# Eight PSUM banks with a home for every tile, five engine orders written anew, and six zero matmuls in place of nineteen

## The chip, the cores and the metric

The kernel runs on the 8 cores of one Trainium2 chip, each core doing one row of a batch of eight. There is no traffic between cores. The metric is the device time in microseconds (us) of the slowest core; lower is better. A core has five engines that run their own instruction lists and meet only at semaphores: TensorE (PE in the profile; PEld is its weight load), VectorE (DVE), ScalarE (ACT), GpSimd (POOL) and SyncE (SP), which here issues nearly all DMAs. TensorE writes only into PSUM, eight banks of 128 partitions by 512 fp32 numbers; here each bank is one tensor.

## The reference

Two transformer layers on `x` (512 tokens by 256 features in each batch row) with a context of 64 rows. Each attention adds to `x`, and so does each feed-forward part:

```python
x = x + _L0_xattn_ref(_layernorm(x), ctx_1024, wq, wk, wv, wo, rel_bias)   # 16 heads of 16, relative bias
x = x + _L0_ffn_ref(_layernorm(x), router_w, router_b, expert_w, expert_b) # 8 experts, top 1, gated
x = x + _L1_xattn_ref(_layernorm(x), ctx_1024, ctx_1024, Wq, bq, Wk, bk, Wv, bv, Wo, bo)
x = x + _L1_ffn_ref(_layernorm(x), fast_b, w_fc, w_proj, u, v, gate)

# _L0_ffn_ref: all experts' products, one chosen by argmax, times its probability
out_all = jnp.einsum('th,ehd->ted', xt, expert_w) + expert_b[None, :, :]
e_out = jnp.take_along_axis(out_all, idx[:, None, None], axis=1)[:, 0, :]
# _L1_ffn_ref: weights rounded to -1, 0, 1 with a scale for each row, hidden width 1024
h = _bitlinear(x, w_fc) + gate * (x @ v.T @ fast_b.T @ u.T)
return _bitlinear(jnp.maximum(h, 0.0) ** 2, w_proj)
```

## The kernel before

The 512 tokens are two **chunks** of 256, called c = 0 and c = 1, each of two tiles of 128 tokens. The work of each engine is cut into **pieces** with short names, and `PROGRAMS` holds for each engine the order of its pieces, written out by hand as `name/chunk`. An engine goes strictly by its list: a piece that waits holds up all pieces behind it. The same name on two engines is the same step: PE computes into PSUM, ACT or DVE read it out. The names in this text:

- Attention of layer l (0 or 1): `x0`, `x2` transposes of the normalised tokens; `q` the queries; `ka`, `va` keys and values (once); `m` scores for the row maxima, reduced by DVE; `t` the maxima transposed; `s` the scores, four bank-sized products, read out by ACT with Exp into `prob`; `w` the sums of the probabilities and `d` their transpose, inverted by DVE and spread by ACT; `v` the weighted values; `r` the inverses transposed, multiplied by DVE into `att`; `o` the output product, added to `x` by DVE with the statistics of the next layer norm. `n1a` is the rest of those statistics and POOL's inverse root, `n1b` the normalising (likewise n0, n2, n3). Chunk 1 of layer 0 also adds a relative bias from `bmax` (in `m0/1`) and `bst` (in `s0/1`), both made by the chip: `bl` computes lines, stores them to HBM, and the DMAs `bm` and `bt` load them back spread out.
- Experts: `x1` transposes, which ACT and DVE split into a high and a low half (`xh`, `xl`); `g` the router; `ea0` to `ea3` and `eb0` to `eb3` the products, each one token tile with two experts in one bank by six matmuls; `h` and `b` the one-hot rows and the chosen bias. Experts 0 to 3 are read out by ACT (`e0`, `e1`) and added up by POOL; 4 to 7 are added by DVE (`e2`, `e3`), after `b`, which waits for POOL. `we0` to `we3` split the expert weights; `es`, `et` sum their absolute values; `a0`, `g0`, `f0` (and `a1`, `g1`, `f1`) find the scales.
- Last part: `st` row sums of the ternary weights on ACT; `yf`, `yg`, `yw`, `yx` rounding; `tf`, `tg`, `tw`, `tx` the ternary weights, with transposes on PE; `sa`, `ub`, `tu`, `l` the side branch; `c0` to `c3` the hidden layer, by PE, then ACT (Relu and Square), POOL (squares) and DVE (low half); `pa`, `pb`, `ya`, `yb` the output product; `sr` its scales.
- `lx`, `lc`, `lq0`, `le`, ... on SP load x, the context, the weights; `le` is the expert weight of 2 MB.

**Banks.** Every piece has a fixed bank: all transposes `tp`, most attention steps and scales `at`, queries and half of the outputs `pj`, keys, values and weighted values `nd`, and the ring `r0` to `r3` for the maxima, scores, experts and hidden layer. Two semaphores belong to a bank: `ready` (PE wrote) and `freed` (the reader is done). `use()` counts from PE's list how often the bank was used before, and PE waits for that count before it writes.

**Zero matmuls.** `keep_warm` issues matmuls of zeros, 128x512, ahead of a piece; `WARM` says how many. The piece `sr` (`out_scales`) does not call it, so that its entry of 18 issues nothing.

## Time and profile before

| | before |
|---|---|
| median of 3 runs, all cores | 144.71 us (142.86 to 146.25) |
| profiled execution, its own time | 140.9 us |
| its span on the slowest core (core 3) | 139.1 us (134.9 to 139.1 over the cores) |
| busy on core 3: PE, DVE, ACT, POOL | 104.7, 87.3, 70.6, 49.7 us |

The profile shows one execution. The span of a core runs from its first to its last instruction; the execution's time is 1.8 us longer than the longest span. Busy time of PE overlaps itself, since matmuls are pipelined and their ends modelled. "idle before <-releaser" in a row is the time that the engine stood still ahead of that row and whose event ended it.

### The profile page before, as it was taken

The page shows a single profiled execution, that of the slowest core. Times are in us where ns is not written, and L with a number is a line of the kernel's source. Part 1 is how long each engine was busy: PE and PEld are TensorE (multiplying, and loading weights), DVE is VectorE, ACT ScalarE, POOL GpSimd, SP SyncE. Part 2 cuts the span into 40 slices and gives each one's busy share as a digit, 9 for nine tenths or more (in the row PEclk, how much of TensorE's full clock was granted, in tenths as well). Part 3 has the DMA queues.
Part 4 walks back from the last instruction along what each step waited for, and adds up shares of the span by engine and source line. Part 5 has one row for each costly group of instructions (what it writes and reads, how often), then busy time and mean ns, then how long its engine had stood idle before and what let it go on. Part 6 is the DMA issues. An engine that isn't in the chain of part 4 may idle for free. (4 is left out here: it accounts for less than half of the span.)

```text
span 139.1 us, 2263 instructions; the slowest of 8 cores (134.9 to 139.1 us)
## 1 busy us (share of the span) xinstructions
PE 104.7 (75%) x786; PEld 64.9 (47%) x786; DVE 87.3 (63%) x226; ACT 70.6 (51%) x144; POOL 49.7 (36%) x70
## 2 busy tenths in 40 slices
PE   0034886875897869899959988476797886999980
PEld 0014564333445535544324445154446376988860
DVE  0234828493745837639698969959634777353973
ACT  3110478997261077158906316137827535799620
POOL 8220700000000694029604995400094101278930
PEclk9999999999559999999999999999999999999998
DMA  2999995799900000000000000000000000000022
GB/s 43 256 309 325 322 324 113 201 287 188 166 21 0 0 0 5 0 0 0 0 0 5 0 0 0 5 0 0 5 0 0 5 0 0 0 5 0 0 75 75
DMA packets 8478, 9.50 MB, mean 68 GB/s; under 512 B 6124, under 2 KB 7060, under 8 KB 8084
## 3 DMA queue, kind: packets, MB, share of 16 engines
q1 hardware_dynamic: 8276, 9.11, 24.3%
q10 hardware_dynamic: 192, 0.26, 0.9%
q8 instruction: 6, 0.10, 0.3%
q14 instruction: 4, 0.03, 0.1%
HBM read 8.82 MB, written 0.55 MB: 67 GB/s over the span
## 5 line engine op out<-in xcount | busy, mean ns | idle before, releaser
L442 POOL TENSOR_TENSOR rstd<-ve,neghalf 128x2 f32<-128x2 f32 x8 | 6.8, 852 | 61.8 <-DVE ve L833 61.8
L1072 PE MATMUL ps_r<-ewh,xh 128*128 128x512 f16 x32 | 12.2, 381 | 1.6 <-DVE x L948 1.6
L1072 PE MATMUL ps_r<-ewh,xl 128*128 128x512 f16 x32 | 12.1, 379 | 0.0
L1072 PE MATMUL ps_r<-ewl,xh 128*128 128x512 f16 x32 | 12.1, 379 | 0.0
L840 DVE TENSOR_SCALAR xn<-x,mv,rstd 128x256 f32<-128x256 f32 x16 | 9.7, 646 | 2.8 <-POOL rstd L442 2.6
L574 ACT ACTIVATE prob<-ps_r 128x512 f32<-128x512 f32 x16 | 8.3, 606 | 5.9 <-PE ps_r L1206 5.9
L870 DVE TENSOR_REDUCE mx<-ps_r 128x8 bf16<-128x512 f32 x16 | 9.9, 682 | 2.1 <-PE ps_r L1072 2.1
L520 POOL TENSOR_TENSOR ew_s<-prob 128x512 f32<-128x512 f32 x7 | 8.6, 1232 | 4.8 <-ACT prob L689 4.7
L545 ACT ACTIVATE xT<-ps_tp 128x512 f32<-128x512 f32 x4 | 2.4, 596 | 14.6 <-PE ps_tp L1129 14.6
L1030 DVE TENSOR_TENSOR ewl<-ew_s,ewh 128x512 f16<-128x512 f32 x8 | 6.8, 868 | 3.7 <-POOL ew_s L520 3.6
L1129 PE MATMUL ps_tp<-con_s,xn 128*128 128x128 f32 x32 | 5.7, 299 | 4.5 <-DVE xn L840 4.5
L1400 PE MATMUL ps_r<-xh,tfc 128*128 128x256 f16 x32 | 7.9, 273 | 0.0
L1401 PE MATMUL ps_r<-xl,tfc 128*128 128x256 f16 x32 | 7.9, 273 | 0.0
L689 ACT ACTIVATE prob<-ps_r,cs 128x256 f32<-128x256 f32 x16 | 6.6, 466 | 1.1 <-PE ps_r L1404 1.1
L1103 PE MATMUL ps_at<-ohb,relp 32*48 32x224 bf16 x1 | 0.3, 348 | 8.6 <-DVE relp L729 8.6
L1129 PEld LDWEIGHTS ps_tp<-con_s,xn 128*128 128x128 f32 x32 | 3.9, 150 | 6.3 <-issue 5.4
L948 DVE SCALAR_TENSOR_TENSOR x<-ps_r,gse,x 128x256 f32<-128x256 f32 x16 | 6.6, 476 | 0.3
L827 DVE BATCH_NORM_STATS2 st<-x 128x6 f32<-128x256 f32 x8 | 3.0, 417 | 5.0 <-DMA x<-x 4.7
L1235 PE MATMUL ps_at<-prob,con_s 128*32 128x256 f32 x64 | 5.1, 447 | 1.0 <-ACT mT L566 0.7
L847 DVE TENSOR_TENSOR xl<-ps_tp,xh 128x512 f16<-128x512 f32 x4 | 2.8, 690 | 4.7 <-ACT xh L547 4.7
L1072 PEld LDWEIGHTS ps_r<-ewh,xh 128*128 128x128 f16 x32 | 3.1, 97 | 5.5 <-DVE x L948 2.1
L1072 PE MATMUL ps_pj<-wvo_s,att 128*128 128x256 f32 x16 | 4.4, 398 | 1.5 <-issue 1.0
(224 smaller groups left out, 290.0 us busy)
## 6 DMA issues: line engine op xcount, KB each, us to landing
ew_s<-ew SPq DMA_DIRECT2D x1, 2048.0 KB, 13.3
wp_s<-wp SPq DMA_DIRECT2D x1, 1024.0 KB, 10.3
wfc_s<-wfc SPq DMA_DIRECT2D x1, 1024.0 KB, 12.2
wvo_s<-wvo SPq DMA_DIRECT2D x2, 512.0 KB, 7.1
bst<-bias_lines SPq DMA_DIRECT2D x2, 480.0 KB, 11.4
x<-x SPq DMA_DIRECT2D x2, 256.0 KB, 6.0
wkq_s<-wkq SPq DMA_DIRECT2D x1, 512.0 KB, 9.4
out<-x SPq DMA_DIRECT2D x4, 128.0 KB, 1.7
```

What stands on the lines that cost most here:

```text
L442: pool.tensor_tensor(rstd[n][:, tiles(c)], ve[n][:, tiles(c)], neghalf[:, tiles(c)], ALU.pow).then_inc(ln_rstd[n], 1)
L520: pool.tensor_tensor(sq[:, ms, cols(c)], relu[:, ms, cols(c)], relu[:, ms, cols(c)], ALU.mult).then_inc(sq_ready[j][c], 1)
L574: act.activation(prob[l][:].rearrange("p (m j) t -> p j m t", m=KT)[:, j, :, cols(c)], bank[b_][:].rearrange("p (m t) -> p m t", m=KT), AC ...
L689: ins = act.activation(relu[:, m, cols(c)], bank[RING[j]][:, h * W:(h + 1) * W], ACT.Relu, scale=cs[:, m:m + 1])
L840: dve.tensor_scalar(xn[n][:, i], xs[n][:, i], mv[n][:, i, 0:1], rstd[n][:, i:i + 1], ALU.subtract, ALU.mult).then_inc(xn_ready[n], 1)
L870: dve.tensor_reduce(mx[l][:, first_tile(c) + i].rearrange("p (j r) -> p j r", j=PJ)[:, :, 2 * m:2 * m + 2], bank[b_][:].rearrange("p (j h ...
L948: return dve.scalar_tensor_tensor(xs[2][:, i], bank[b_][:, h * D:(h + 1) * D], gse[:, i, e:e + 1], xs[2][:, i], ALU.mult, ALU.add)
L1030: dve.tensor_tensor(rl[:, ms, cols(c)], sq[:, ms, cols(c)], rh[:, ms, cols(c)], ALU.subtract).then_inc(rl_ready[j][c], 1)
L1072: last = pe.matmul(dst, lhsT, rhs, start=n == 0, stop=n == len(terms) - 1)
L1129: last = pe.transpose(bank["tp"][:, k * W + ii * P:k * W + (ii + 1) * P], xn[n][:, first_tile(c) + ii, k * P:(k + 1) * P], ident)
L1400: pe.matmul(dst, tfc[:, k, ms], xh[3][:, k, cols(c)], start=k == 0, stop=False)
L1401: pe.matmul(dst, tfc[:, k, ms], xl[3][:, k, cols(c)], start=False, stop=False)
```

## The change

Every PSUM tile gets a home of its own. `HOMES` names the bank of each piece and chunk (for `m`, `s`, `o`, `tf` and `tw`, which need several tiles, one after another with +), and all eight banks serve all kinds of tiles. `place()` gives a tile's bank, its two semaphores and its turn, counted from PE's list as `use()` did. A piece whose reader is waited for is asked for by that place. The five orders are new. `WARM` has six zero matmuls in place of the 19 that the kernel before issues. No computing instruction is added or taken away otherwise, and the sizes of all products, read-outs and loads are the same. In PE's and the other engines' pieces every `bank["at"]`, `ready["at"]`, `use("at", ...)` and the like becomes the field of a place; one such piece is shown last.

```diff
 RING = ["r0", "r1", "r2", "r3"]
-WARM = {"eb2/0": 1, "f0/0": 1, "ka0/0": 1, "ka1/0": 1, "m0/1": 5, "q0/0": 2, "r1/1": 1, "sr/0": 18, "t1/1": 5,
-        "w0/1": 2}
+WARM = {"f0/0": 5, "ka0/0": 1}
 BANKS = ["tp", "at", "pj", "nd"] + RING
-TILE_BANKS = ["pj", "nd"]
+RESULTS = ("ya", "yb")
 SQUARE_ON_DVE = {(3, 1)}
-USES = {
-    "tp": dict(x0=1, x1=1, x2=1, x3=1, h=1, tf=2, tw=2, tu=1),
-    "at": dict(t0=1, t1=1, w0=1, w1=1, d0=1, d1=1, r0=1, r1=1, l=1, bl=1,
-               **{f"{k}{g}": 1 for k in "gf" for g in range(2)}, sa=1, sr=1),
-    "pj": dict(q0=1, q1=1, o0=1, o1=1, g=1, b=1, ya=1),
-    "nd": dict(v0=1, v1=1, o0=1, o1=1, ka0=1, ka1=1, va0=1, va1=1, yb=1),
-}
-for _j, _bank in enumerate(RING):
-    USES[_bank] = dict(m0=1, m1=1, s0=1, s1=1,
-                       **{f"e{'ab'[_j % 2]}{ep}": 1 for ep in range(4) if ep % 2 == _j // 2}, **{f"c{_j}": 1})
+HOMES = {name: tuple(text.split("+")) for name, text in {
+    "b/0": "at", "b/1": "r0", "bl": "r1", "c0/0": "r1", "c0/1": "r3", "c1": "at", "c2/0": "r2", "c2/1": "r1",
+    "c3/0": "pj", "c3/1": "nd", "d0/0": "nd", "d0/1": "pj", "d1/0": "r2", "d1/1": "r0", "ea0/0": "pj", "ea0/1":
+    "r3", "ea1/0": "r3", "ea1/1": "r1", "ea2/0": "r0", "ea2/1": "tp", "ea3/0": "pj", "ea3/1": "at", "eb0/0": "at",
+    "eb0/1": "tp", "eb1/0": "tp", "eb1/1": "at", "eb2": "nd", "eb3/0": "r1", "eb3/1": "r3", "f0": "at", "f1": "pj",
+    "g/0": "r3", "g/1": "pj", "g0": "nd", "g1": "pj", "h/0": "r2", "h/1": "nd", "ka0": "nd", "ka1": "at", "l/0":
+    "r3", "l/1": "nd", "m0/0": "r2+r1+tp+r2", "m0/1": "tp+r3+r0+nd", "m1/0": "tp+r3+r0+r1", "m1/1": "pj+r1+r0+nd",
+    "o0/0": "nd+r3", "o0/1": "r0+r2", "o1/0": "r0+nd", "o1/1": "r1+at", "q0/0": "r1", "q0/1": "pj", "q1/0": "r3",
+    "q1/1": "tp", "r0/0": "r1", "r0/1": "r3", "r1/0": "r2", "r1/1": "at", "s0/0": "r1+pj+tp+at", "s0/1":
+    "r0+r3+at+r2", "s1/0": "r0+nd+r2+r3", "s1/1": "nd+r0+at+tp", "sa": "r3", "sr": "pj", "t0/0": "at", "t0/1": "tp",
+    "t1": "r2", "tf": "r0+nd", "tu": "r1", "tw": "r3+r0", "v0/0": "r1", "v0/1": "r0", "v1/0": "r1", "v1/1": "tp",
+    "va0": "nd", "va1": "pj", "w0/0": "nd", "w0/1": "tp", "w1/0": "at", "w1/1": "r2", "x0/0": "at", "x0/1": "pj",
+    "x1/0": "pj", "x1/1": "r1", "x2/0": "r2", "x2/1": "r1", "x3": "tp", "ya/0": "at", "ya/1": "pj", "yb/0": "tp",
+    "yb/1": "at",
+}.items()}
...
 PROGRAMS = {
     "sp": """
-        lx/0 lc/0 lq0/0 lx/1 lk0/0 le/0 bl/0 lp/0 lr/0 lf/0 bm/0 lv0/0 lv1/0 lk1/0 ls/0 bt/0 lb/0 ya/0 yb/0 ya/1 yb/1
+        lx/0 lx/1 lq0/0 le/0 lk0/0 lc/0 ls/0 bl/0 lp/0 lf/0 bm/0 lv0/0 bt/0 lk1/0 lr/0 lv1/0 lb/0 ya/0 yb/0 ya/1 yb/1
     """,
     "pool": """
-        n0a/0 n0a/1 kb0/0 n1a/0 eb/0 n1a/1 e0/0 e1/0 n2a/0 e0/1 e1/1 n2b/0 kb1/0 n2b/1 n2a/1 ub/0 n3a/0 n3a/1 c0/0 c1/0
-        c2/0 c0/1 c3/0 c1/1 c2/1 yb/0 ya/0
+        n0a/0 n0a/1 kb0/0 eb/0 n1a/0 n1a/1 e0/0 e1/0 e0/1 e1/1 n2a/0 kb1/0 n2a/1 ub/0 n2b/0 n3a/0 n2b/1 n3a/1 c0/0 c1/0
+        c2/0 c3/0 c0/1 c1/1 c2/1 yb/0 ya/0
     """,
     "act": """
-        k0/0 bl/0 x0/0 es/0 q0/0 x0/1 et/0 q0/1 st/0 t0/0 we0/0 s0/0 we1/0 w0/0 we2/0 d0/0 v0/0 t0/1 s0/1 x1/0 w0/1
-        we3/0 d0/1 g/0 v0/1 h/0 e0/0 x1/1 e1/0 yf/0 g/1 yg/0 e0/1 e1/1 h/1 x2/0 yw/0 q1/0 x2/1 q1/1 t1/0 yx/0 tf/0 s1/0
-        t1/1 w1/0 d1/0 v1/0 s1/1 w1/1 tu/0 d1/1 v1/1 x3/0 l/0 tw/0 x3/1 c0/0 c1/0 l/1 c2/0 c0/1 c3/0 c1/1 c2/1 c3/1
+        k0/0 bl/0 x0/0 x0/1 es/0 et/0 q0/0 q0/1 st/0 t0/0 we0/0 s0/0 we1/0 w0/0 t0/1 v0/0 we2/0 d0/0 s0/1 yf/0 w0/1 d0/1
+        v0/1 x1/0 yw/0 we3/0 g/0 e0/0 x1/1 e1/0 h/0 yg/0 g/1 e0/1 e1/1 h/1 x2/0 tf/0 q1/0 x2/1 t1/0 q1/1 s1/0 yx/0 w1/0
+        t1/1 v1/0 d1/0 s1/1 tu/0 w1/1 d1/1 v1/1 x3/0 tw/0 l/0 c0/0 x3/1 c1/0 l/1 c2/0 c3/0 c0/1 c1/1 c2/1 c3/1
     """,
     "dve": """
-        n0a/0 k0/0 ka0/0 n0a/1 n0b/0 n0b/1 q0/0 m0/0 a0/0 g0/0 f0/0 m0/1 st/0 va0/0 q0/1 sa/0 we0/0 ka1/0 d0/0 we1/0
-        r0/0 o0/0 n1a/0 we2/0 n1b/0 x1/0 d0/1 g/0 r0/1 o0/1 n1a/1 n1b/1 x1/1 a1/0 we3/0 g/1 b/0 e2/0 e3/0 n2a/0 tf/0
-        n2b/0 tg/0 b/1 e2/1 e3/1 n2a/1 q1/0 n2b/1 m1/0 g1/0 m1/1 q1/1 f1/0 va1/0 d1/0 tw/0 r1/0 o1/0 n3a/0 d1/1 n3b/0
-        r1/1 tx/0 x3/0 o1/1 l/0 n3a/1 n3b/1 x3/1 sr/0 c0/0 l/1 c1/0 c2/0 c3/0 c0/1 ya/0 yb/0 c1/1 c2/1 c3/1 ya/1 yb/1
+        n0a/0 k0/0 n0a/1 n0b/0 n0b/1 sa/0 ka0/0 a0/0 q0/0 g0/0 m0/0 q0/1 f0/0 m0/1 st/0 a1/0 va0/0 we0/0 d0/0 we1/0
+        we2/0 g1/0 r0/0 o0/0 n1a/0 d0/1 ka1/0 n1b/0 r0/1 x1/0 o0/1 n1a/1 g/0 n1b/1 we3/0 x1/1 tf/0 g/1 b/0 tg/0 e2/0
+        e3/0 n2a/0 b/1 e2/1 n2b/0 e3/1 n2a/1 va1/0 n2b/1 q1/0 m1/0 f1/0 m1/1 q1/1 d1/0 tw/0 r1/0 tx/0 o1/0 n3a/0 d1/1
+        n3b/0 r1/1 sr/0 x3/0 o1/1 l/0 n3a/1 n3b/1 x3/1 l/1 c0/0 c1/0 c2/0 c3/0 c0/1 yb/0 c1/1 c2/1 ya/0 c3/1 ya/1 yb/1
     """,
     "pe": """
-        bl/0 ka0/0 x0/0 q0/0 x0/1 m0/0 q0/1 g0/0 f0/0 t0/0 m0/1 va0/0 s0/0 sa/0 ka1/0 w0/0 d0/0 v0/0 r0/0 t0/1 o0/0 s0/1
-        x1/0 w0/1 d0/1 g/0 v0/1 r0/1 ea0/0 o0/1 h/0 eb1/0 eb0/0 x1/1 ea1/0 g/1 ea2/0 eb2/0 b/0 eb3/0 ea3/0 ea0/1 eb0/1
-        ea1/1 h/1 eb1/1 ea2/1 eb2/1 b/1 ea3/1 eb3/1 x2/0 q1/0 va1/0 m1/0 x2/1 q1/1 g1/0 t1/0 m1/1 tf/0 s1/0 f1/0 t1/1
-        w1/0 s1/1 d1/0 v1/0 r1/0 tu/0 o1/0 w1/1 d1/1 v1/1 r1/1 x3/0 o1/1 l/0 tw/0 sr/0 c0/0 x3/1 c1/0 c2/0 l/1 c3/0 c0/1
-        c1/1 c2/1 pa/0 pb/0 ya/0 yb/0 c3/1 pb/1 pa/1 ya/1 yb/1
+        bl/0 x0/0 x0/1 q0/0 sa/0 ka0/0 q0/1 g0/0 m0/0 f0/0 t0/0 m0/1 s0/0 va0/0 t0/1 g1/0 w0/0 v0/0 d0/0 s0/1 r0/0 o0/0
+        w0/1 ka1/0 d0/1 v0/1 r0/1 x1/0 o0/1 g/0 ea0/0 eb0/0 ea1/0 eb1/0 x1/1 eb2/0 h/0 g/1 ea2/0 b/0 ea0/1 ea3/0 eb0/1
+        ea1/1 eb1/1 eb3/0 h/1 ea2/1 b/1 eb2/1 ea3/1 eb3/1 tf/0 x2/0 va1/0 q1/0 x2/1 m1/0 q1/1 f1/0 t1/0 s1/0 m1/1 sr/0
+        w1/0 t1/1 v1/0 d1/0 s1/1 r1/0 tu/0 o1/0 w1/1 v1/1 d1/1 tw/0 r1/1 x3/0 o1/1 l/0 c0/0 c1/0 x3/1 c2/0 l/1 c3/0 c0/1
+        c1/1 pb/0 c2/1 c3/1 yb/0 pa/0 ya/0 pa/1 pb/1 ya/1 yb/1
     """,
 }
 ORDERS = {e: [(w.split("/")[0], int(w.split("/")[1])) for w in text.split()] for e, text in PROGRAMS.items()}
 
 
-def use(bank, name, c, k=0):
+def homes(name, c):
+    return HOMES.get(f"{name}/{c}", HOMES.get(name, ()))
+
+
+def turn(name, c, i=0):
 
     at = ORDERS["pe"].index((name, c))
-    return sum(USES[bank].get(n, 0) for n, _ in ORDERS["pe"][:at]) + k
+    own = homes(name, c)
+    return 1 + own[:i].count(own[i]) + sum(homes(n, k).count(own[i]) for n, k in ORDERS["pe"][:at])
 
...
+@dataclass
+class Place:
+
+    psum: object
+    ready: object
+    freed: object
+    turn: int
...
+        def place(name, c, i=0):
+
+            b_ = homes(name, c)[i]
+            return Place(bank[b_], ready[b_], freed[b_], turn(name, c, i))
...
-            def free(b_, name, c, k=0):
-
-                wait(pe, freed[b_], use(b_, name, c, k))
-
-            def keep_warm(b_, name, c):
+            def free(name, c, i=0):
+
+                at = place(name, c, i)
+                wait(pe, at.freed, at.turn - 1)
+
+            def keep_warm(name, c):
 
                 for _ in range(WARM.get(f"{name}/{c}", 0)):
-                    pe.matmul(bank[b_][:], idle[:, 0:P], idle[:, P:], start=True, stop=True)
+                    pe.matmul(place(name, c).psum[:], idle[:, 0:P], idle[:, P:], start=True, stop=True)
...
-                    b_ = RING[j]
-                    free(b_, f"c{j}", c)
-                    keep_warm(b_, f"c{j}", c)
+                    at = place(f"c{j}", c)
+                    free(f"c{j}", c)
+                    keep_warm(f"c{j}", c)
                     if c == 0:
-                        pe.wait_ge(freed["tp"], use("tp", "tf", 0, KT))
-                        pe.wait_ge(freed["tp"], use("tp", "tu", 0, 1))
+                        for k in range(KT):
+                            pe.wait_ge(place("tf", 0, k).freed, place("tf", 0, k).turn)
+                        pe.wait_ge(place("tu", 0).freed, place("tu", 0).turn)
                     for h in range(2):
                         m = 2 * j + h
```

## Rows read from the trace of the kernel before

**Rows 1.** The page's head, and the granted clock in its 40 slices, in tenths.
```profile
span 139.1 us, 2263 instructions; the slowest of 8 cores (134.9 to 139.1 us)
...
PEclk9999999999559999999999999999999999999998
```
**Rows 2.** Span and mean granted TensorE clock of two cores.
```profile
core 3: 139.1 us, clock 0.971
...
core 5: 134.9 us, clock 1.000
```
**Rows 3.** Windows of core 3: length, busy times, granted clock, DMA share, GB/s.
```profile
35.00:42.00 7.00, 6.38 (x45) 2.95 (x44) 3.73 (x10) 3.07 (x5) 0.00 (x0) 0.53 0.53 86
...
54.30:82.70 28.40, 25.92 (x134) 11.86 (x133) 21.65 (x52) 12.50 (x32) 14.14 (x11) 1.00 0.00 1
```
**Rows 4.** SP's timeline and the landing of `bst`: start, length of the issue.
```profile
25.71 3.16 SPq L405 DMA_DIRECT2D bst<-bias_lines  x2
...
DMA to landing us min/median/max: 10.4/11.4/12.4
```
**Rows 5.** ACT's timeline: the expert sums `es`, then `t0/0` behind the row sums `st`.
```profile
16.42 1.91 ACT L609 ACTIVATE ewl<-ew_s 128x2048 f16<-128x2048 f32 x1 [0.15 <-DMA ew_s<-ew]
...
30.18 0.38 ACT L566 ACTIVATE mT<-ps_at 128x256 bf16<-128x256 bf16 x1
...
32.33 2.07 ACT L574 ACTIVATE prob<-ps_r 128x512 f32<-128x512 f32 x4 [0.73 <-PE ps_r L1206]
```
**Rows 6.** PE's timeline, layer 0 attention: m0/1, s0/0, sa, w0/0, o0/0, s0/1, x1/0.
```profile
26.99 0.38 PE L1072 MATMUL ps_r<-kb,qb 128*128 128x512 bf16 x1 [0.37 <-issue]
...
30.98 0.71 PE L1199 MATMUL ps_r<-q,kd 32*128 32x256 f32 x8 [0.56 <-issue]
...
33.99 0.58 PE L1336 MATMUL ps_at<-vfb_s 16*128 16x16 f32 x4 [1.65 <-DMA vfb_s<-vfb]
...
35.87 1.94 PE L1235 MATMUL ps_at<-prob,con_s 128*32 128x256 f32 x16
...
42.97 1.10 PE L1072 MATMUL ps_pj<-wvo_s,att 128*128 128x256 f32 x4
...
44.86 0.71 PE L1199 MATMUL ps_r<-q,kd 32*128 32x256 f32 x8
...
48.71 0.41 PE L1129 MATMUL ps_tp<-con_s,xn 128*128 128x128 f32 x2 [0.38 <-DVE xn L840]
```
**Rows 7.** PE's timeline: the router g/0, and o0/1.
```profile
52.47 0.17 PE L1072 MATMUL ps_pj<-rwh,xh 128*128 128x8 f16 x1
...
56.36 1.10 PE L1072 MATMUL ps_pj<-wvo_s,att 128*128 128x256 f32 x4 [0.56 <-issue]
```
**Rows 8.** PE's timeline: first and last of 18 expert matmuls in a row, then x2/1.
```profile
71.33 0.39 PE L1072 MATMUL ps_r<-ewh,xh 128*128 128x512 f16 x1 [1.58 <-DVE x L948]
...
75.01 0.38 PE L1072 MATMUL ps_r<-ewh,xl 128*128 128x512 f16 x1
...
89.25 0.67 PE L1129 MATMUL ps_tp<-con_s,xn 128*128 128x128 f32 x4 [1.31 <-DVE xn L840]
```
**Rows 9.** DVE's timeline: n2b/0 beside POOL's adds, then b/1 and the eight adds e2/1, e3/1.
```profile
76.01 2.68 DVE L840 TENSOR_SCALAR xn<-x,mv,rstd 128x256 f32<-128x256 f32 x2
...
81.93 0.88 DVE L938 SCALAR_TENSOR_TENSOR x<-ps_pj,gt,x 128x256 f32<-128x256 f32 x2 [1.23 <-POOL x L469]
82.85 3.40 DVE L948 SCALAR_TENSOR_TENSOR x<-ps_r,gse,x 128x256 f32<-128x256 f32 x8
```
**Rows 10.** PE's timeline, layer 1 attention: the second half of tf, then o1/0.
```profile
96.22 0.62 PE L1346 MATMUL ps_tp<-identb,tfn 128*128 128x128 bf16 x8 [1.11 <-ACT tfc L668]
...
106.11 1.10 PE L1072 MATMUL ps_pj<-wvo_s,att 128*128 128x256 f32 x4 [0.54 <-DVE att L889]
```
**Rows 11.** ACT's timeline: x3/1 just ahead of c0/0.
```profile
119.60 0.60 ACT L547 ACTIVATE xh<-ps_tp 128x512 f16<-128x512 f32 x1 [1.01 <-PE ps_tp L1129]
```
**Rows 12.** DVE's timeline: the last computing instruction of the core.
```profile
136.53 0.42 DVE L1042 TENSOR_TENSOR x<-x 128x256 f32<-128x256 f32 x1
```

470 lines of the change are left out of this document (238 added, 232 removed).

## The prediction

> **What bounds the kernel now.** I read the page first. No engine is full: PE is the busiest, at 104.7 of 139.1 us, and the granted clock in the slices is whole except for two [rows 1]. So the time is a chain that passes from engine to engine, and what counts is which wait ends last in each stretch. Next come the cores: the slowest had a mean clock of 0.971 and took 139.1 us, while a core with no loss of clock took 134.9 [rows 2]. The difference lies in one stretch, 35 to 42 us, where the granted clock was 0.53, so near the lower level of 1.2 GHz [rows 3]. Then I followed PE's timeline, since every stage passes through it, and asked of each gap and of each long piece who was late. Five things stand out.
>
> (a) Up to 31 us ACT sets the pace. The maxima `t0/0` are copied at 30.18, behind `es`, `et` and the row sums `st` on ACT's list [rows 5]; s0/0 follows at 30.98 [rows 6]. The biased maxima m0/1 start at 26.99, as `bmax` lands.
> (b) Between s0/0 and its sums w0/0 (35.87), PE waits for the loads of `sa` (1.65 us) and then does `ka1`, both ahead of w0/0 on its list. The probabilities were ready at 32.33 + 2.07 = 34.4 [rows 5, 6], and the idle PE falls to the low clock: w0/0 takes 1.94 us there [rows 3, 6].
> (c) s0/1, 3.85 us of PE (44.86 to 48.71), stands behind o0/0, and x1/0 behind s0/1 [rows 6]. Chunk 1 starts its attention only then, so that o0/1 falls into the expert stage (2.46 us with its wait) [rows 7].
> (d) The expert stage, 54.3 to 82.7, is PE's: 25.9 of 28.4 us busy [rows 3]. 18 matmuls in a row start 3.68 us apart, 0.216 each, so that the 96 need 20.8 us. One wait of 1.58 us is for a ring bank that DVE frees late [rows 8].
> (e) After PE's last expert product DVE still has nearly all of e2/1 and e3/1 to add (3.40 us from 82.85), as b/1 waited 1.23 us for POOL; x2/1 begins at 89.25 [rows 8, 9].
>
> **The change, part by part.** I follow the new lists with the durations of before. Each step is a checkpoint of the core with the longest span.
>
> *Start.* x0/0 and x0/1 no longer stand behind `ka0` on DVE and PE. This gives nothing by itself, as ACT waits for the expert weights at 16.42 in any case [rows 5]. In the new load order only 0.32 MB fewer lie ahead of them, about 1 us, and q0/1 comes ahead of `st` without a gap. ACT reaches t0/0 at about 28 (bounds 27 to 30.2). `bmax` lands as before, since as many bytes are ahead of it: m0/1 at 27.0, eight matmuls of 0.216, then s0/0 at 28.9 instead of 31.0.
>
> *Sums.* `sa` is now early, `ka1` late. s0/0 takes 1.35 (30.98 to 32.33), the Exp 2.07, so w0/0 at 32.4 instead of 35.9 [rows 5, 6]. The gain so far is 3.5 us, but I don't bank all of it, since s0/1 now stands between d0/0 and r0/0: w0/0, v0/0 and d0/0 to 35.0, s0/1 to 38.8, r0/0, `att` and hand-overs 1.4, o0/0 at 40.2 instead of 42.97 [rows 6]. **Gain 2.8 us.** A new wait sits here: s0/1 needs `bst`, and behind it on PE are r0/0, o0/0 and all that follows. `bst` was issued at 25.71 and landed up to 12.4 us later, at 38.1 [rows 4]. In the new order 1.1 MB of loads go behind it, so I expect it near 35. If it lands at 38.1 as before, o0/0 starts at 43.3.
>
> *Chunk 1 early.* From o0/0 to the router g/0 took 9.5 us (42.97 to 52.47) with s0/1 in it [rows 6, 7]. Now w0/1, ka1, d0/1, v0/1, r0/1, x1/0 and o0/1 stand there, about 8.7 us, paced by DVE and ACT; g/0 at 48.9 and the first expert product at 49.1 instead of 54.3: **5.2 us by here** (2.8 of it from above).
>
> *Experts.* Of the 28.4 us, 2.46 (o0/1), 1.58 (ring wait) and 0.22 (one zero matmul) go. With eight banks I find no tile whose former owner is still held when PE comes: the nearest are h/1, which needs DVE through e2/0, and eb3/0, which needs ACT's e1/1. I allow 0.8 for what I overlook. **3.5 us more**: the last product ends at 74.0 instead of 82.7. DVE must keep up. It was busy 21.65 us in that window [rows 3], so it fits, with little left over.
>
> *Tail of the experts.* POOL now adds for chunk 1 ahead of n2a/0, and e2/1 comes before the last product, so half of the 3.40 is left. The 3.0 us from the end of the adds (86.25) to x2/1 stay [rows 8, 9]; n2b/0 adds 0.7 (an estimate, a quarter of what it took beside POOL). So 5.4 us instead of 6.6: **1.2 us**. POOL held up n2b/0 in the trace: its two instructions took 2.68 us [rows 9]. In the new order n2b/0 lies beside POOL's n2a/0 and kb1.
>
> The Trainium skill, SBUF — State Buffer, section Who interferes with whom, says that a VectorE instruction in a two-port mode and a GpSimd instruction lock each other out for their whole length. The 2.68 us agree. By that rule n2b/0 stays near 2.7, and this part gives 0.8 us less than nothing.
>
> *Layer 1 attention.* From x2/1 to o1/0 16.9 us (89.25 to 106.11). The ternary transposes, with ACT's copy between their halves (a wait of 1.11 us and two halves near 0.55, 2.2 in all), go to the time before x2/0 [rows 8, 10]; m0/1's counterpart m1/0 comes onto the path for 1.0. POOL now does `ub` ahead of n2b/0, whose result o1/0 needs. I find it done about 1 us ahead of need. **1.2 us**, bounds -1 to 3.
>
> *Last part.* From o1/0 to the last instruction 30.8 us (106.11 to 136.95) [rows 10, 12]. ACT's chain of eight hidden pieces starts after a wait of 1.01 us for x3/1 [rows 11]; now c0/0 comes ahead of x3/1, and of the 24 output matmuls at the end eight are left behind c3/1. **1.9 us**.
>
> *Zero matmuls.* 13 fewer at 0.216 us are 2.8 us of PE work, most of it in waits. Nothing beyond the 0.22 is counted; what they may have bought is a rival, below.
>
> **Sum.** 5.2 + 3.5 + 1.2 + 1.2 + 1.9 = 13.0 us. The profiled execution's own time is 140.9 (span 139.1 and 1.8 around it), which becomes 127.9. The median of the runs shown is 3.8 above that execution, so I forecast 144.7 - 13.0 = **131.7 us**. A following of lists by hand counts each wait that I see and none that I don't; without my allowances it would give 16 us.
>
> **Rivals.**
> 1. *The load.* `bst` lands no sooner than before, and PE stands at s0/1 with everything behind it. That takes 3.1 us of the sum and invites a stretch at the low clock, 2 to 3 us more: 137.5. For it: the DMA share was still 0.53 over 35 to 42 us [rows 3]. Against: the order of bytes is really changed.
> 2. *DVE becomes the bound in the experts.* It has the same 21.65 us of work (plus a weight split) in a window that shrinks from 28.4 to 25, and waits inside it for ACT's Exp behind `yg`. Each chunk's chain of small instructions then delays b, e2 and e3. The tail is as before and the expert stage gives half: 144.7 - 9 = 136, or with the layer 1 parts at their low bounds 138.5.
> 3. *The orders swap waits for waits.* All later gains vanish, and only the earlier s0/1 counts, or not even that: 143. For it: chains of six stages, each with its own late piece, as before. Against: (b), (c) and (e) are plain waits on list neighbours.
> 4. *The clock (slower).* 13 zero matmuls fewer leave PE with too little to do in 24 to 27 us and in the layer 1 attention. In the trace the granted clock fell to 0.53 after the stretch in which PE waited 1.65 us for `sa` [rows 6], and one such stretch cost the core 4.2 us against its undisturbed neighbour [rows 2, 3]. The change is slower once more than about three such stretches are added (13 / 4.2), which needs the layer 1 attention (84 to 115 us, whole before [rows 1]) at the low level nearly throughout: 148. The Trainium skill, TensorE: Matmul & The Clock Gate, section What's actually happening, has the low clock as the default that activity releases, and so speaks against taking the zero matmuls away. The trace agrees with its direction in that one stretch.
> 5. *Not what it says.* The 18 zero matmuls of `sr` were never issued, so their removal is nothing; this changes no number.
>
> **Chances.** Forecast (128 to 135) 0.52; rival 1 0.13; rival 2 0.19; rival 3 0.09; rival 4 0.07. Two per cent of 144.7 is 2.9 us, about what a measurement of this kernel can tell from no change. Faster by more: 0.85; within it 0.09; slower by more 0.06. The range reaches from 127 (no allowances, 144.7 - 16, and the lower of the runs) to 141 (both 1 and 2 at once, 144.7 - 4).
>
> **What would show it.** Right: w0/0 at 32 to 33; s0/1 before r0/0 and done by 40; first expert matmul near 49; PE without a gap over 1 us among the experts; the last product at 73 to 75; x2/1 at 79 to 80; o1/0 near 95. Wrong: a wait at s0/1 with the load as its releaser (rival 1), DVE at over nine tenths and PE gaps released by it from 50 to 75 (rival 2), slices at half clock after 42 us (rival 4). I would be most wrong if one list neighbour that I took as early is late in the first 50 us, as all later checkpoints hang on it.

## The result, and the profile after

The changed kernel takes **129.62 us** (median of 4 runs, 128.01 to 129.81) against 144.68 us for the kernel before in the same rounds (4 runs, 142.86 to 146.25). The ratio is 0.9125, with a 95% interval of 0.9009 to 0.9241: 15 us, or 9%. Ratios, here and below, leave out executions in which the cores of one half of the chip took over 1% longer at a lower granted clock, or that lie over 1.5% above the kernel's fastest. The profiled execution of the changed kernel took 129.79 us, with a span of 128.0 us, 11.1 us less than the profiled one of before. The forecast was 131.7 us.

The head of the page, the granted clock in 40 slices, and two cores answer to [rows 1, 2].

```profile
span 128.0 us, 2242 instructions; the slowest of 8 cores (124.6 to 128.0 us)
...
PEclk9999985999995899999999999999999999999999
...
core 1: 126.0 us, clock 0.999
...
core 7: 128.0 us, clock 0.972
```

Two falls of the clock are left on the slowest core, both in the first third. The next fence is PE's timeline of core 7 up to the first expert product, beside [rows 6, 7]: the second queries q0/1, w0/0, s0/1, o0/0, g/0, ea0/0.

```profile
18.81 3.42 PE L1097 MATMUL ps_pj<-xT,wq_s 128*128 128x256 f32 x8
...
33.80 1.07 PE L1260 MATMUL ps_nd<-prob,con_s 128*32 128x256 f32 x16 [0.18 <-ACT prob L595]
...
37.85 0.48 PE L1224 MATMUL ps_r<-q,kd 32*128 32x256 f32 x2 [1.75 <-issue]
...
44.44 1.10 PE L1097 MATMUL ps_nd<-wvo_s,att 128*128 128x256 f32 x4 [0.98 <-DVE att L912]
...
53.14 0.17 PE L1097 MATMUL ps_r<-rwh,xh 128*128 128x8 f16 x1
...
53.45 0.38 PE L1097 MATMUL ps_pj<-ewh,xh 128*128 128x512 f16 x1
```

q0/1 takes 3.42 us, and 1.89 where the clock is whole. ACT cannot start its row sums until then, and copies t0/0 no earlier than 29.43 (ACT's timeline, beside [rows 5]):

```profile
22.26 0.60 ACT L575 ACTIVATE qb<-ps_pj 128x512 bf16<-128x512 f32 x1 [2.79 <-PE ps_pj L1097]
...
29.43 0.38 ACT L586 ACTIVATE mT<-ps_at 128x256 bf16<-128x256 bf16 x1
```

PE stands 1.75 us ahead of s0/1, whose last operand is the bias stack. SP issued it in two halves at 23.36, and the second landed up to 13.5 us later, near 37.6 (beside [rows 4]; the page names no releaser for the wait, "issue" stands there):

```profile
23.36 1.67 SPq L425 DMA_DIRECT2D bst<-bias_lines  x2
...
DMA to landing us min/median/max: 8.7/11.1/13.5
```

Three windows of core 7: q0/1, s0/1, and the experts. Length, busy time of each engine, granted clock, DMA share, GB/s (beside [rows 3]):

```profile
18.00:22.00 4.00, 4.00 (x15) 3.36 (x15) 2.76 (x9) 1.44 (x3) 2.04 (x2) 0.57 0.94 272
38.00:42.50 4.50, 4.50 (x44) 3.21 (x44) 1.28 (x3) 0.00 (x0) 3.22 (x6) 0.62 0.14 56
...
53.45:76.92 23.47, 23.05 (x126) 10.24 (x123) 21.17 (x57) 11.08 (x32) 13.91 (x12) 1.00 0.00 1
```

In the experts PE is busy 23.05 of 23.47 us, DVE 21.17. Of PE's wait of 1.58 us for a ring bank [rows 8], one of 0.41 is left, at h/1. Then the rest of PE's timeline, x2/1 and o1/0 [rows 8, 10], and on DVE n2b/0 and the last instruction [rows 9, 12]:

```profile
71.09 0.28 PE L1327 MATMUL ps_nd<-identb,oh 128*24 128x128 bf16 x2 [0.41 <-DVE x L971]
...
81.91 0.67 PE L1154 MATMUL ps_r<-con_s,xn 128*128 128x128 f32 x4 [0.54 <-DVE xn L863]
...
96.15 1.10 PE L1097 MATMUL ps_r<-wvo_s,att 128*128 128x256 f32 x4 [0.54 <-DVE att L912]
```
```profile
76.59 0.93 DVE L863 TENSOR_SCALAR xn<-x,mv,rstd 128x256 f32<-128x256 f32 x2
...
125.42 0.42 DVE L1066 TENSOR_TENSOR x<-x 128x256 f32<-128x256 f32 x1
```

Gains by stretch, slowest core against slowest core, worked out from these starts and those of [rows 6 to 12]:

| stretch | before | after | gain | forecast |
|---|---|---|---|---|
| start to o0/0 | 42.97 | 44.44 | -1.5 | 2.8 |
| o0/0 to g/0 | 9.5 | 8.7 | 0.8 | 0.8 |
| g/0 to the first expert product | 1.9 | 0.3 | 1.6 | 1.6 |
| first to last expert product, starts | 27.9 | 23.3 | 4.6 | 3.5 |
| last product to x2/1 | 7.0 | 5.2 | 1.8 | 1.2 |
| x2/1 to o1/0 | 16.9 | 14.2 | 2.6 | 1.2 |
| o1/0 to the end | 30.8 | 29.7 | 1.1 | 1.9 |
| sum | 137.0 | 125.8 | 11.1 | 13.0 |

The first stretch went the wrong way, and everything from g/0 on was worth 11.8 us where 9.4 were forecast (sums of the last five rows, by the unrounded starts). So that no single core decides, here are means over the eight cores of each kernel, from the same starts on every core's timeline; the kernels after the second are those of the experiments. Core 3 of the kernel before had a stretch at the low clock in front of its o0/0, and the mean of its cores is 40.5 there, not 42.97: measured from the mean, even the 40.2 of the forecast would have been a gain of 0.3 us at that point.

| kernel | s0/0 | o0/0 | g/0 | experts, first to last start | end |
|---|---|---|---|---|---|
| before | 30.7 | 40.5 | 50.0 | 27.9 | 134.6 |
| after | 30.0 | 42.5 | 51.2 | 23.3 | 123.9 |
| old_then_new | 31.2 | 41.0 | 50.6 | 22.9 | 129.0 |
| new_then_old | 29.9 | 41.2 | 49.9 | 26.4 | 131.7 |
| before_new_warm | 31.6 | 42.2 | 52.5 | 27.7 | 137.2 |
| fill_waits | 28.6 | 41.3 | 50.0 | 23.8 | 123.2 |
| bias_last | 29.4 | 40.4 | 49.1 | 23.9 | 122.5 |
| bias_last_fill | 28.8 | 40.2 | 48.9 | 23.3 | 121.7 |
| squares_dve | 29.3 | 40.8 | 49.5 | 23.7 | 124.5 |
| old_loads_sa_late | 28.8 | 46.3 | 55.0 | 23.3 | 127.7 |

One profiled execution stands behind each row. new_then_old and squares_dve have the same first part as the changed kernel, and their o0/0 differs from its by 1.3 and 1.7 us: differences of that size between two rows tell nothing by themselves. What is steadier is the time from s0/0 to o0/0 and its relation to the load of the bias stack (`bst`), read from every core's timeline:

| kernel | `bst` landed, mean (range) | cores that waited for it at s0/1 | s0/0 to o0/0 | cores at the low clock in 15 to 24 us |
|---|---|---|---|---|
| before | 38.4 (37.2 to 39.5) | 0 | 9.7 | 0 |
| after | 36.1 (34.0 to 37.6) | 5 | 12.4 | 6 |
| new_then_old | 35.2 (33.5 to 36.3) | 3 | 11.3 | 4 |
| squares_dve | 34.8 (33.2 to 36.1) | 4 | 11.5 | 4 |
| fill_waits | 34.9 (34.0 to 36.0) | 0 | 12.7 | 0 |
| bias_last | 35.1 (33.6 to 36.2) | 2 | 11.0 | 5 |
| bias_last_fill | 35.4 (33.1 to 37.2) | 4 | 11.4 | 0 |

"Waited" means that the products started 0.30 us behind the landing, the same on each of these cores (0.05 us in the last two kernels, where the wait stands inside the piece). A core of the changed kernel that doesn't wait and keeps its clock takes 5.8 us from s0/0 to s0/1 and 5.0 from there to o0/0.

The experiments ask what the first stretch is worth, what holds it up, and what the loads, banks and zero matmuls do by themselves.

### The profile page after: what moved, and what is told of

Read it like the earlier page. It is cut to its first block and busy times, and to the rows that moved or that the text cites. A ratio compares the mean times of both kernels' runs of the same rounds, so it can differ in the third digit from the quotient of the medians.

```text
span 128.0 us, 2242 instructions; the slowest of 8 cores (124.6 to 128.0 us)
## 1 busy us (share of the span) xinstructions
PE 100.8 (79%) x773; PEld 65.0 (51%) x773; DVE 87.7 (69%) x226; ACT 70.6 (55%) x144; POOL 46.7 (37%) x70
## 5 line engine op out<-in xcount | busy, mean ns | idle before, releaser
L1054 DVE TENSOR_TENSOR ewl<-ew_s,ewh 128x512 f16<-128x512 f32 x8 | 9.4, 1222 | 0.1
L1224 PE MATMUL ps_r<-q,kd 32*128 32x256 f32 x32 | 5.5, 446 | 4.6 <-ACT mT L586 2.8
L595 ACT ACTIVATE prob<-ps_r 128x512 f32<-128x512 f32 x8 | 4.6, 602 | 6.6 <-PE ps_r L1231 6.6
L472 POOL TENSOR_TENSOR kb<-kraw,con_s 128x512 bf16<-128x512 f32 x4 | 4.1, 1042 | 9.3 <-DVE kd L767 9.3
L518 POOL CAST ebp<-eb_s 24x256 bf16<-24x256 f32 x1 | 0.4, 386 | 16.9 <-DMA eb_s<-eb 16.9
L893 DVE TENSOR_REDUCE mx<-ps_r 128x8 bf16<-128x512 f32 x10 | 6.4, 676 | 0.0
L1097 PE MATMUL ps_r<-wvo_s,att 128*128 128x256 f32 x20 | 5.2, 390 | 1.3 <-issue 0.8
L718 ACT ACTIVATE ewh<-prob 128x512 f16<-128x512 f32 x8 | 5.0, 630 | 0.3
L837 DVE SCALAR_TENSOR_TENSOR ewl<-ew_s,sc,ewh 128x1024 f16<-128x1024 f32 x4 | 4.9, 1256 | 0.0
L630 ACT ACTIVATE ewl<-ew_s 128x2048 f16<-128x2048 f32 x2 | 3.8, 1911 | 1.9 <-DMA ew_s<-ew 1.9
L1097 PEld LDWEIGHTS ps_r<-wvo_s,att 128*128 128x128 f32 x20 | 3.6, 189 | 2.2 <-issue 1.2
L637 ACT ACTIVATE ewh<-ew_s,sc 128x1024 f16<-128x1024 f32 x4 | 4.6, 1147 | 0.0
## 6 DMA issues: line engine op xcount, KB each, us to landing
ew_s<-ew SPq DMA_DIRECT2D x1, 2048.0 KB, 12.7
wfc_s<-wfc SPq DMA_DIRECT2D x1, 1024.0 KB, 12.7
bst<-bias_lines SPq DMA_DIRECT2D x2, 480.0 KB, 11.1
out<-x SPq DMA_DIRECT2D x4, 128.0 KB, 1.7
```

The lines of the kernel that those rows point to most:

```text
L472: pool.tensor_tensor(kb[l][:, m].rearrange("p (h s) -> p h s", s=S), bc(kraw[l][:, m], 1, 2 * PJ), bc(c_s["hmask"], 2, S), ALU.mult).then_ ...
L595: act.activation(prob[l][:].rearrange("p (m j) t -> p j m t", m=KT)[:, j, :, cols(c)], at.psum[:].rearrange("p (m t) -> p m t", m=KT), ACT ...
L637: act.activation(ewh[:, :, EP[ep]], ew_s[:, :, EP[ep]], ACT.Copy, scale=sc[:, G_MOE, C_EW:C_EW + 1]).then_inc(ewh_ready, 1)
L718: act.activation(rh[:, ms, cols(c)], relu[:, ms, cols(c)], ACT.Square).then_inc(rh_ready[j][c], 1)
L837: dve.scalar_tensor_tensor(ewl[:, :, EP[ep]], ew_s[:, :, EP[ep]], sc[:, G_MOE, C_EW:C_EW + 1], ewh[:, :, EP[ep]], ALU.mult, ALU.subtract). ...
L893: dve.tensor_reduce(mx[l][:, first_tile(c) + i].rearrange("p (j r) -> p j r", j=PJ)[:, :, 2 * m:2 * m + 2], at.psum[:].rearrange("p (j h s ...
```

## The experiments

Experiments 1 to 3 ran on one chip with the kernel before among them (142.37 us), 5, 6, 8 and 11 on one (143.92), and 4, 7, 9 and 10 on one (143.90). "End" is the end of the last DVE instruction. The changed kernel itself is in none of these groups, so that its 129.62 us stand on another set of runs than theirs. Where that matters I give the mean span over the eight cores and all executions of a kernel, which is 125.8 us for the changed kernel (125.3 to 126.1 over its four executions).

**1. Half the orders each.** The cut is at ea0/0 on PE, e0/0 on ACT and POOL. The diff gives the rule for one list, not the lines.

```diff
 # old_then_new: loads, lists, banks and zero matmuls of before up to the cut
-PROGRAMS["pe"] = new
+PROGRAMS["pe"] = old[:"ea0/0"] + [pieces left over, in the order of new]
 # new_then_old: the reverse
+PROGRAMS["pe"] = new[:"ea0/0"] + [pieces left over, in the order of old]
```

> All five orders and the homes of before up to the first expert product (g/0 and r0/1 included), from there the new orders and homes; zero matmuls of before in the first part, none after. Theory A, from the checkpoints of the two traces: the first 50 us gave nothing in the end (o0/0 even 1.5 us later), and the experts and what follows gave all. Then this kernel has nearly the whole gain: 130 to 133 us, ratio 0.90 to 0.92. Theory B, the split of my prediction: 5.2 of the gain lie before the experts, and this kernel takes 136 to 138 us, ratio 0.94 to 0.955.

> The other half: the new load order, orders and homes up to the first expert product, from there the order of before on the banks of before. Theory A: 143 to 146 us, ratio 0.99 to 1.01, though o0/1 has left the expert stage and may leave 1 to 2 us there. Theory B: 138.5 to 140.5, ratio 0.96 to 0.97.

Old, then new: 140.08 us median, single times from 134.32 to 146.06, too scattered for a ratio against 142.37 for before, and in neither of the two ranges expected. Its profiled execution took 134.3. New, then old: 137.3 us, 136.5 to 139.55, ratio 0.9889 (0.9689 to 1.009), which is no sure difference; its times lie below both ranges expected in the median, and the interval reaches into both.

The traces tell more. By the means of the table the end is 5.6 us earlier with the new later part, 3.0 with the new first part, and 10.8 with both, 2.2 more than the sum. The mean spans over all executions say 4.6 (132.5 against 137.1) and 2.9 (134.2). With the new first part alone g/0 is no earlier (49.9 against 50.0); what is gained is in the experts (26.4 against 27.9), since o0/1 is done before they start. In old_then_new o0/1 is ahead of them as well, on the path, and the mixture leaves a transpose of layer 1's scales (g1) in PE's way (PE's timeline, core 5):

```profile
52.50 0.27 PE L1096 MATMUL ps_pj<-con_s,am 128*4 128x128 f32 x1 [1.91 <-DVEq L755]
52.62 1.96 PE L1057 MATMUL ps_r<-wvo_s,att 128*128 128x256 f32 x8
54.42 0.38 PE L1057 MATMUL ps_pj<-ewh,xh 128*128 128x512 f16 x1
```

So the pair prices the later part at 4.6 to 5.6 us as it ran, and up to 1.9 more without that wait, and the first part at about 3, of which 1.5 come in the experts.

**2. More banks for the old orders.** Homes can't be exchanged outright: under the other orders PE would wait for a bank whose reader stands behind it. Tried was a part, three tiles moved off the ring and off each other.

```diff
+"t0/1": "tp", "ea0/1": "at", "eb0/1": "nd"   # before: at, r0, r1
```

> The orders, loads and zero matmuls of before; only three tiles change their bank: t0/1 from at to tp, ea0/1 from r0 to at, eb0/1 from r1 to nd. If banks by themselves are worth little and only open the way to other orders: the ring wait of 1.58 us and the wait of t0/1 (0.79) go, worth 0.5 to 1.5 us in the end, 143 to 144.5, ratio 0.99 to 1.00. If the fixed banks were the cost themselves: 140 or less.

145.18 us (144.31 to 147.49) against 142.37, and no ratio could be given. On core 2, as on the seven others, the last expert product starts 27.1 us after the first, where it was 27.9 before, and the wait of 1.58 us for a ring bank [rows 8] is gone. So these three banks give 0.8 us in the experts and none that the time shows. The mean span is even 2.1 us longer (139.2 against 137.1), and the profiled execution shows one place: all eight cores are at the low clock for 3 to 7 us between 85 and 99 us, in layer 1's attention, where one core was before. Why three moved tiles bring that is open. What all the new homes give the new orders wasn't tried, so their share of the 15 us has no price.

**3. The old zero matmuls in the new kernel.**

```diff
-WARM = {"f0/0": 5, "ka0/0": 1}
+WARM = {"eb2/0": 1, "f0/0": 1, "ka0/0": 1, "ka1/0": 1, "m0/1": 5, "q0/0": 2, "r1/1": 1, "sr/0": 18,
+        "t1/1": 5, "w0/1": 2}
```

> The changed kernel with the table of zero matmuls of before (19 issued instead of 6). If the zero matmuls neither buy nor cost anything: 129.0 to 130.5. If they hold the clock up in 15 to 43 us, where the changed kernel's core 7 fell twice: 127 to 128.5, and fewer low stretches over the cores. If they stand in the way: 131.

129.02 us (128.65 to 129.47), ratio 0.9227 (0.9162 to 0.9292), where the changed kernel has 0.9125 (0.9009 to 0.9241): no difference. The mean spans agree (126.0 and 125.8). With the new orders the table of zero matmuls is worth nothing that shows either way.

**4. The new zero matmuls in the old kernel.**

```diff
-WARM = {"eb2/0": 1, "f0/0": 1, "ka0/0": 1, ...
+WARM = {"f0/0": 5, "ka0/0": 1}
```

> The kernel before with the new table of zero matmuls (5 ahead of f0/0, 1 ahead of ka0/0, none elsewhere), lists, loads and banks as before. If zero matmuls in PE's pauses hold up its clock, more cores fall to the low level in the first 50 us and perhaps in the second layer's attention: 145 to 148 us. If they only take their own 0.2 us each where PE is busy, the time is that of before or up to 1 us below it: 143 to 144.7.

144.51 us (143.76 to 145.86), ratio 1.0101 (0.9965 to 1.0237), nothing that can be measured. Yet the clock is worse. Core 6, window behind its wait for the low-rank factors:

```profile
35.00:49.00 14.00, 12.62 (x80) 7.17 (x83) 7.15 (x16) 3.84 (x6) 0.90 (x1) 0.54 0.22 38
```

It stays low for some 14 us, twice as long as in [rows 3]. Five of the eight cores fell between 30 and 50 us, where three did before; the three others have spans of 136.4 to 136.5 us against 142.0 on core 6. The mean span over all executions is 139.2 us against 138.0. So rival 4 has a basis under the old orders, where PE waits and then has a busy stretch at the low clock; under the new ones nothing of it shows (experiment 3).

**5. Zero matmuls in the two waits of the new kernel.**

```diff
-WARM = {"f0/0": 5, "ka0/0": 1}
+WARM = {"f0/0": 5, "ka0/0": 1, "sa/0": 6, "s0/1": 8}
```

> The changed kernel with 14 more zero matmuls: 6 while PE waits 1.50 us for the low-rank factors ahead of the second queries, 8 while it waits 1.75 us for the bias stack ahead of s0/1. If idle PE is what brings the low clock there (the second queries 3.42 us instead of the first ones' 3.35 less their overlap; s0/1 4.9 us instead of 3.85), the granted clock stays whole at 18 to 22 us and at 38 to 42 us, t0/0 comes up to 1 us earlier and o0/0 up to 2 us earlier: 127.5 to 129 us. If the falls come from elsewhere, the slices look as before and the time is that of the changed kernel, 129.6. If the zero matmuls run over the waits, they cost at most 14 x 0.216 = 3 us: 132.6.

The clock came back: in windows of 3 us from 12 to 50 us, seven of the changed kernel's cores show a granted clock under 1.00 somewhere, and one core does here. The two windows of core 7 that had 0.57 and 0.62, in this kernel:

```profile
18.00:22.00 4.00, 2.84 (x12) 1.48 (x11) 3.33 (x9) 3.44 (x7) 2.04 (x2) 1.00 0.81 238
38.00:42.50 4.50, 3.52 (x30) 2.57 (x31) 1.55 (x4) 3.57 (x8) 4.02 (x6) 1.00 0.00 2
```

The time is 129.05 us (128.78 to 129.87), 0.6 less, with no ratio, where up to 2 us were expected; the mean span is 125.6 against 125.8 us. The two entries did different things.

The six ahead of sa work: no core is at the low clock between 15 and 24 us, where six, four and four are in the kernels with the same first part, and s0/0 comes at 28.6 us in the mean. On the same chip it came at 29.3 in squares_dve, so I put their worth at 0.7 us; against the changed kernel it would be 1.4.

The eight ahead of s0/1 cost more than they save. The load had mostly landed when PE came, and PE first worked through the zeros (core 0, PE's timeline; `bst` landed there at 34.2):

```profile
33.39 1.89 PE L1091 MATMUL ps_r<-idle 128*128 128x512 bf16 x8
35.21 0.48 PE L1224 MATMUL ps_r<-q,kd 32*128 32x256 f32 x2
```

s0/1 starts 7.5 to 7.7 us behind s0/0 on seven cores, where a core that waits for nothing takes 5.8: 1.7 us, which are eight times 0.216. From s0/0 to o0/0 it is 12.7 us in the mean against 11.5 in squares_dve, and by o0/0 the gain of the start is gone (41.3 against 40.8). What they save is the low clock at s0/1: two cores of the changed kernel, 4 and 7, take 6.6 us from s0/1 to o0/0 and one takes 5.6, while all cores here take 5.0. But so do all cores of squares_dve and new_then_old, which have no zeros there. The fence windows above show the clock of core 7 alone.

The Trainium skill, TensorE: Matmul & The Clock Gate, section What's actually happening, takes activity as what releases the high clock; these two traces agree with it on core 7, with 0.57 and 0.62 against 1.00.

**6. The bias stack's products last.** The direct test of rival 1.

```diff
-                    if biased(l, c):
-                        pe.wait_ge(bst_loaded, 32)
...
                         if biased(l, c):
                             for j in range(PJ):
+                                pe.matmul(dst[m][j], sel[ROW[j], m], mT[l][ROW[j], cols(c)], start=False, stop=False)
+                            if m == 0:
+                                pe.wait_ge(bst_loaded, 32)
+                            for j in range(PJ):
                                 for part in range(3):
-                                    pe.matmul(dst[j][:, 0:TB], identb[:], bst[:, part, m * PJ + j], start=False, stop=False)
-                        for j in range(PJ):
-                            last = pe.matmul(dst[j], sel[ROW[j], m], mT[l][ROW[j], cols(c)], start=False, stop=True)
+                                    last = pe.matmul(dst[m][j][:, 0:TB], identb[:], bst[:, part, m * PJ + j], start=False, stop=part == 2)
...
```

> The changed kernel, but in the biased scores s0/1 the products with the bias stack come after the plain products and the mT products of the first half, and the wait for the stack's load stands there. PE has about 0.9 us of work (16 of the 32 plain and mT products) that no longer waits. If the wait on the load is on the path to o0/0 and everything behind it, s0/1 ends 0.7 to 0.9 us earlier and the time falls by as much, to 128.7. If s0/1 is late for another reason (the probabilities' banks, the maxima t0/1), nothing moves: 129.6.

**127.92 us** (127.14 to 128.35), ratio 0.8855 (0.8689 to 0.9021). That is 1.7 us under the changed kernel, more than the 0.9 of work that was moved in front of the wait. The two intervals overlap, but the mean spans don't: 124.8 us (124.5 to 125.1 over its four executions) against 125.8 (125.3 to 126.1), so 1.0 us is a better figure. Core 0, PE's timeline: q,kd, then mT, then bst, then r0/0 and o0/0.

```profile
35.75 0.48 PE L1222 MATMUL ps_r<-q,kd 32*128 32x256 f32 x2
...
36.28 0.27 PE L1226 MATMUL ps_r<-mT,selb 32*128 32x256 bf16 x2
...
36.50 0.59 PE L1231 MATMUL ps_r<-bst,identb 128*128 128x160 bf16 x6
...
39.03 0.60 PE L1293 MATMUL ps_r<-con_s,rdx 128*128 128x128 f32 x4
...
40.62 1.10 PE L1097 MATMUL ps_nd<-wvo_s,att 128*128 128x256 f32 x4 [0.99 <-DVE att L912]
```

On this core no wait stands ahead of s0/1 or of its bst products, as the load had landed at 35.1. On cores 3 and 5 it hadn't, and the wait is still there, inside the piece (core 5):

```profile
36.19 0.59 PE L1231 MATMUL ps_r<-bst,identb 128*128 128x160 bf16 x6 [1.60 <-DMA bst<-bias_lines]
```

So the edit doesn't remove the wait, it makes it shorter, and its worth can be read off. Where the load is late, o0/0 starts 5.34 us behind the landing in the three kernels with the unchanged piece (core 1 of the changed kernel: 37.12 to 42.46), and 4.16 in this one (core 5: 36.15 to 40.31): 1.2 us. Where the load is early, s0/0 to o0/0 is 10.83 us without and 10.67 with the edit: 0.2. Between these lies the 1.0 us of the mean spans. That the products start a fixed 0.30 us behind the landing on 12 of the 24 cores of those three kernels, the slowest of the changed kernel among them, and that moving them out of its way shortens the time behind a late landing, shows the wait for the load to be on the path. On core 7 of the changed kernel it cost twice: itself, 1.75 us, and 1.5 us more in s0/1 at the low clock behind it. That second part is not the rule: squares_dve has waits of up to 2.1 us there and no core at the low clock in s0/1.

**7. Edits 5 and 6 together**, with zero matmuls ahead of sa alone.

```diff
+WARM = {"f0/0": 5, "ka0/0": 1, "sa/0": 6}    # and the order of products of 6
```

> The changed kernel with the bias stack's products last in s0/1, and 6 zero matmuls while PE waits for the low-rank factors ahead of sa. If both effects stand by themselves (the wait on the load gone from s0/1; the second queries q0/1 at the whole clock, 1.95 us instead of 2.9 to 3.4), the granted clock is whole from 18 to 22 us on all cores and the time is 0.5 to 1 us below the 127.9 us of the kernel with the first edit alone: 127.0 to 127.5. If the slowest core is not one that fell there, nothing is added: 127.9.

**127.22 us** (125.89 to 127.95, 6 runs), ratio 0.8828 (0.8753 to 0.8903), wholly below the changed kernel's interval, and 127.0 to 127.5 were expected. It is the fastest version that was run. The mean span is 123.7 us (123.4 to 124.2 over the executions), 2.1 below the changed kernel's, where the edits apart have 0.1 and 1.0. That is more than the parts, as edit 5 paid for its eight zero matmuls at s0/1 and this one doesn't. The load was late on four cores here, so that s0/0 to o0/0 is no shorter than in 6 (11.4 against 11.0 us). Seven cores have no loss of clock from 12 to 50 us. The slowest has one:

```profile
core 1: 122.5 us, clock 1.000
...
core 4: 122.1 us, clock 0.998
core 5: 125.6 us, clock 0.983
```

**8. The old order of loads in the new kernel.**

```diff
-lx/0 lx/1 lq0/0 le/0 lk0/0 lc/0 ls/0 bl/0 lp/0 lf/0 bm/0 lv0/0 bt/0 lk1/0 lr/0 lv1/0 lb/0 ...
+lx/0 lc/0 lq0/0 lx/1 lk0/0 le/0 bl/0 lp/0 lr/0 lf/0 bm/0 lv0/0 lv1/0 lk1/0 ls/0 bt/0 lb/0 ...
```

> The changed kernel with the old order of loads on SP (bias stack ls behind lk1, sixteenth instead of seventh). If the load order carries the gain of the first part, the bias stack lands up to 2 us later than 37.7 and the later lists (queries first, low-rank factors early) wait for their data: q0 is no later, sa on PE waits 2 to 4 us longer for its factors and holds up ka0, and o0/0 comes 2 to 5 us later: 132 to 135 us, and the single times scatter more. If the bytes ahead of each need hardly matter, as the first part's gain comes from the lists, the time stays within 1 us of 129.6.

**145.96 us** (144.4 to 146.7, 10 runs), ratio 1.0242 (1.0075 to 1.041) to the kernel before: the whole gain is gone, and more. Both bounds given were far too small. Core 1, PE's timeline:

```profile
34.17 1.03 PE L1361 MATMUL ps_r<-vfb_s 16*128 16x16 f32 x4 [18.35 <-DMA vfb_s<-vfb]
```

The new PE list has sa fifth, ahead of ka0. With the old loads its 17 KB are issued at 24.93 us, behind 7.3 MB of others (the sizes of their issues, added up), and PE stands for 18.35 us with all keys and scores behind it.

**9. The same with sa moved back**, to settle whether that wait is all of it.

```diff
-pe  ... q0/0 sa/0 ka0/0 ... t0/1 g1/0 w0/0 v0/0 d0/0 s0/1 r0/0 ...
+pe  ... q0/0 ka0/0 ... t0/1 w0/0 v0/0 d0/0 sa/0 s0/1 g1/0 r0/0 ...
-dve ... n0b/1 sa/0 ka0/0 ... st/0 a1/0 va0/0 ... we2/0 g1/0 r0/0 ...
+dve ... n0b/1 ka0/0 ... st/0 va0/0 ... we2/0 sa/0 a1/0 g1/0 r0/0 ...
```

> The changed kernel with the old order of loads, and with the side's product sa and what hangs on it (its DVE piece, a1, g1) moved back behind the first sums d0/0. If the 16 us of the run with the old loads alone are that one wait (sa stood 18.35 us on PE for its factors, with ka0 and all keys behind it), they go, and what is left is what the load order gives otherwise: the bias stack is issued 2 to 5 us later, so s0/1 starts near 40 and the time is 131 to 133 us. If other pieces of the new lists need the new load order as well, it stays above 135.

132.64 us (132.56 to 134.31), ratio 0.9275 (0.9191 to 0.9359), inside the range expected. 13.3 of the 16.3 us go with that one wait for 17 KB. The other 3.0 are in the main the bias stack again, which SP issues from 24.98 on and which lands at 38.5 in the mean instead of 36.1, and a clock under 1.00 at s0/1 on all eight cores; by the means o0/0 comes 3.8 us later than in the changed kernel, and from there on the two are alike (core 2, PE's timeline):

```profile
39.36 0.79 PE L1224 MATMUL ps_r<-q,kd 32*128 32x256 f32 x2 [4.47 <-DMA bst<-bias_lines]
```

**10. The new order of loads in the old kernel.**

```diff
-lx/0 lc/0 lq0/0 lx/1 lk0/0 le/0 ...
+lx/0 lx/1 lq0/0 le/0 lk0/0 lc/0 ls/0 ...
```

> The kernel before with the new order of loads on SP and nothing else. If the loads alone brought a part of the gain, it shows here: the wait of 1.65 us for the low-rank factors ahead of w0/0 goes, 1 to 3 us faster than before, 141 to 143. If orders and loads only work together, the old PE list now stands at ka1, which is ahead of w0/0 and whose weights wkq are issued later, after the bias stack, so that w0/0 comes 1 to 3 us later: no faster than before, 144 to 147.

145.9 us (145.41 to 146.38), ratio 1.0171 (1.0102 to 1.024), slower by 1.0 to 2.4% (the mean span by 4.6 us, 142.6 against 138.0), as the second case had it, but by another wait than the one it named. ka0 is second on the old PE list and needs the context, which now comes sixth (core 1, PE's timeline; ka0's products started at 10.08 us on core 3 before):

```profile
15.83 1.97 PE L1072 MATMUL ps_nd<-ctx_s,wk_s 128*128 128x64 f32 x8 [7.46 <-DMA ctx_s<-ctxT]
```

So the new loads alone cost 2.5 us under the old lists (0.0171 of 143.9), the old ones cost 16.3 under the new lists, and neither part has a price of its own. The times lie only 1.0 us apart here.

**11. All squares of the hidden layer on DVE.** Written for something in the profile after: DVE's subtractions (L1054) had slowed to 1222 ns, from 868 before.

```diff
-SQUARE_ON_DVE = {(3, 1)}
+SQUARE_ON_DVE = {(j, c) for j in range(4) for c in range(2)}   # and c0 to c3 off POOL's list
```

> The changed kernel with all eight squares of the hidden layer on DVE (before seven were POOL's and one DVE's). In the changed kernel's trace DVE's subtractions ran 1.29 us each beside POOL's squares and 0.69 us alone. If the two engines slow each other, DVE's subtractions fall to 0.69 us, DVE needs 0.67 + 0.69 = 1.36 us a piece, keeps pace with ACT's 1.4 us a piece, and the last one ends about 2 us earlier: 127.6 to 128.6 us. If the 1.29 us come from the reads of DVE itself, DVE needs nearly 2 us a piece, 16 us for eight, and the end is 3 to 4 us later: 133.

130.3 us (129.75 to 130.95), ratio 0.9009 (0.8868 to 0.9149): no faster, and by the trace slower. Core 7, groups of instructions (busy us, mean ns), the changed kernel first, this one second:

```profile
L1054 DVE TENSOR_TENSOR ewl<-ew_s,ewh 128x512 f16<-128x512 f32 x8 | 9.4, 1222 | 0.1
L1050 DVE TENSOR_TENSOR ew_s<-prob 128x512 f32<-128x512 f32 x1 | 0.7, 674 | 0.0
```
```profile
L1054 DVE TENSOR_TENSOR ewl<-ew_s,ewh 128x512 f16<-128x512 f32 x8 | 6.4, 794 | 0.3
L1050 DVE TENSOR_TENSOR ew_s<-prob 128x512 f32<-128x512 f32 x8 | 5.5, 684 | 0.0
```

The contention is real and was taken away: the subtractions fell from 9.4 to 6.4 us. But the squares came with 4.8 us more, so DVE has 11.9 us of this chain instead of 10.1, and from c0/0 to the end it takes 22.2 us on core 7 instead of 20.3. On the same chip fill_waits and bias_last take 73.2 and 73.4 us from g/0 to the end in the mean, and this kernel 75.0. The expectation compared a piece's 1.36 us with ACT's 1.4 and took the slower one as the pace; it left out that DVE starts late and has other work between.

## Why the prediction came out right, and which step of it failed

**The time** of 129.62 lies 2.1 us below the forecast of 131.7, within its range. Two errors stand behind that and partly cancel, which is luck. The sum was 13.0 us on the profiled execution and measured 11.1. And the forecast carried over the 3.8 us by which the median of before lay above its profiled execution; that excess didn't carry over (129.62 against 129.79). It is no part of any mechanism of the sum. Highest and lowest time lie 4.0 to 5.3 us apart for the kernel before in the three groups, 0.8 to 3.1 for the kernels with the new first part, and 1.0 for before_new_loads, but also only 2.1 (four runs) for before_new_warm, which has the old first part and its loads. What makes the scatter is open.

Of the checkpoints that were to show it right, the slowest core was late at all of these: w0/0 at 33.8 (32 to 33), the first expert product at 53.4 (near 49), the last at 76.7 (73 to 75), x2/1 at 81.9 (79 to 80), o1/0 at 96.2 (near 95). In the mean the first product comes at 51.5 and the last at 74.7. The sign of rival 1, a wait at s0/1 for the load, came.

**Sums, the step that failed.** It put o0/0 at 40.2 and a gain of 2.8 us; o0/0 came at 44.44, a loss of 1.5, and 42.5 in the mean. "In the new order 1.1 MB of loads go behind it, so I expect it near 35." That sentence was nearly right: the stack landed at 36.1 in the mean of the changed kernel and at 34.8 to 35.4 in the five other kernels of the table that have the new loads, against 38.4 before. (The 38.1 of the prediction adds the longest time to the start of the first of two issues; the second started 0.7 later, and core 3's stack landed at 38.8.) Three things were missing. The landing differs from core to core, 34.0 to 37.6, and the time is that of the slowest core: the sum used one figure and gave the wait no price. s0/0 itself was 1.3 us late (next paragraph). And s0/1 was put in at its length at the whole clock. On core 7 these are 1.3 us up to s0/0, 1.5 from there to s0/1 (7.6 where 6.1 were put in), 1.4 from s0/1 to o0/0 (6.6 where 5.2 were put in). Without wait and low clock the path itself takes 10.8 us from s0/0 to o0/0, and 11.3 were forecast. So rival 1 was wrong in its condition, the stack did land sooner, and right in its consequence on five of eight cores, the slowest among them. By rival 1 the total would have been 137.5; its price of 5 to 6 us is more than the 2.9 us measured.

**Start.** t0/0 was to be copied at 28 and was at 29.43, for a reason not foreseen: PE waits 1.50 us for the low-rank factors, and q0/1 then runs at the low clock. Experiments 5 and 7 show that zero matmuls in the wait remove the fall; s0/0 then came at 28.6 and 28.8 us in the mean, where 28.9 was forecast.

**Loads.** The forecast gave the load order no price beyond the bias stack and about 1 us at the start. Experiments 8 to 10 show 16.3 us of dependence, 13.3 of them at sa. It is a dependence between two lists, not a gain, and so didn't show in the forecast; a reader who takes the lists apart must know it.

**Chunk 1 early** is right in its second half: o0/0 to g/0 8.7 us, the same to 0.1 us on every core of the changed kernel, and the first product 0.3 us behind it.

**Experts.** The mechanism is right, the size too small: 4.6 instead of 3.5. The allowance of 0.8 for waits overlooked was not needed but for 0.41 at h/1, one of the two tiles named, and beyond the terms of the sum and that wait some 0.8 us went that no term had counted. DVE was busy 0.90 of the time (21.17 of 23.47), close to what rival 2 asked for, and PE still had no wait above 0.41. By the means 1.5 us of the 4.6 come with o0/1 out of the experts (new_then_old, 26.4 against 27.9) and 3.1 with their own order and banks (23.3).

**Tail** 1.8 instead of 1.2. n2b/0 was to take 0.7 us and took 0.93; POOL's keys beside it ended 0.45 us after its start. The 2.7 us of the rule in the prediction didn't come, as so little of the two overlapped.

**Layer 1 attention** gave 2.6 instead of 1.2. `ub` on POOL was no hold-up, and the wait for the ternary transposes is gone from the path. **Last part** 1.1 instead of 1.9: the subtractions on DVE now stand beside POOL's squares and are 1222 ns each instead of 868, 2.8 us more for eight. How much of that is on the path isn't settled, as experiment 11 could only take it away by giving DVE more to do.

**Rival 3** (waits for waits) is true of the first stretch alone; from g/0 on the gains stand. **Rival 4** (clock): the falls moved to other places, on seven cores where six had them before, none in layer 1's attention. Experiment 5 puts what the falls ahead of 24 us cost at 0.7 us in the mean, and s0/1 at the low clock cost cores 4 and 7 another 1.5 each. **Rival 5** was without number and stays so: new_old_warm has the 18 zero matmuls of `sr` in its table and no more time.

## What to carry to other kernels

Write an engine's list and the order of loads as one thing: a piece moved forward on an in-order engine must have its smallest operand moved forward too, since 17 KB late held everything for 18 us. Ask when a load lands on the last of the eight cores, not on one: here it differed by 3.6 us. Where a wait on a load can't be removed, put the products that don't need the load in front of it inside the same piece; that took 1.2 us off each core on which the load was late and cost nothing where it wasn't. Zero matmuls in a wait are different: six of them restored the clock and gained 0.7 us where every core waits, and eight of them cost up to 1.7 us where the wait is sometimes there and sometimes not.

## What of the hardware was not expected

**DVE and POOL.** A subtraction on DVE with two operands in SBUF and 512 elements a partition took 0.69 us with POOL quiet, and 1.29 (five in 6.47 us) beside POOL's squares of the same size, which read SBUF as well. DVE and POOL timelines of core 7:

```profile
112.34 6.47 DVE L1054 TENSOR_TENSOR ewl<-ew_s,ewh 128x512 f16<-128x512 f32 x5
```
```profile
112.66 5.60 POOL L540 TENSOR_TENSOR ew_s<-prob 128x512 f32<-128x512 f32 x4 [1.07 <-ACT prob L712]
```

POOL's took 1.40 each, and 1.04 to 1.16 where it was alone. Both lose. The Trainium skill, SBUF — State Buffer, section Who interferes with whom, has it that a VectorE instruction with two SBUF inputs contends with a GpSimd instruction that reads SBUF. The trace agrees, and experiment 11 too: without the squares on POOL the mean fell to 794 ns, and the two subtractions that stayed long (1.10) stood beside POOL's last adds.

**A clock of 0.8 on half the cores.** In experiments 5, 6 and 11 the granted clock of cores 0 to 3 was 0.81 to 0.85 in the experts from 68 to 72 us, with PE busy without a gap before and in it, and cores 4 to 7 had 1.00. Experiment 8, on the same chip, shows it too, in its own experts. These took 23.9 to 24.6 us on the first four cores and 23.3 on the others. Core 0 of bias_last:

```profile
68.00:72.00 4.00, 4.00 (x17) 1.48 (x17) 3.73 (x12) 0.37 (x1) 3.27 (x4) 0.81 0.02 4
72.00:76.00 4.00, 4.00 (x34) 2.46 (x33) 3.53 (x10) 0.14 (x1) 1.34 (x2) 0.98 0.00 0
```

No core of the changed kernel's profile shows it, nor of the profiles of the other two groups, and no wait stands ahead of it; no run here shows its cause. It hides a part of the gain of that group: in cores 4 to 7 alone the mean span is 125.0 us for experiment 5 and 124.7 for 6, against 125.7 for the changed kernel.

**The load of the bias stack.** It took 8.7 to 13.5 us from issue to landing on core 7 of the changed kernel. Its second half, in the mean of eight cores, took 11.2 to 12.0 us in each of the eight kernels with the new order of loads and 12.4 to 13.3 in each of the six with the old one. So the new order brings it in 3.4 us earlier, 2.2 by the earlier issue and 1.2 by a shorter time to landing. Whether that is the loads now behind it or those no longer ahead of it, no run tells apart.
